# More filling products on TensorE around the arrival of x: 12, 9 and 8 in place of 3, 4 and 3

## The diff under test

Three numbers in TensorE's list: the group behind the landing of x has 12 products in place of 3, the one behind epsilon 9 in place of 4, and the one behind the transposes 8 in place of 3. The group behind the roots keeps its 3.

```diff
     pe = [
-        ('keep', 3, 'x'), ('keep', 4, 'stats1'), ('keep', 3, 'rstd1'), ('xTa',), ('xTv',), ('keep', 3, ''), ('q1', 1), ('k1', 1), ('mT',), ('k1', 0),
+        ('keep', 12, 'x'), ('keep', 9, 'stats1'), ('keep', 3, 'rstd1'), ('xTa',), ('xTv',), ('keep', 8, ''), ('q1', 1), ('k1', 1), ('mT',), ('k1', 0),
```

## The program it belongs to

```python
x = layernorm(tgt, ln1_g, ln1_b)
q, k, v = heads(x @ sa_wqkv)                       # C x 3C
wei = softmax(mask(causal, padding, q @ k.T * C ** -0.5))
result = tgt + merge(wei @ v) @ sa_wproj + sa_bproj
xq, xs = layernorm(result, ln2_g, ln2_b), layernorm(src, ln2_g, ln2_b)
k2, v2 = heads(xs @ ed_wkv)
q2 = heads(xq @ ed_wq)
result = result + merge(softmax(q2 @ k2.T * C ** -0.5) @ v2) @ ed_wproj + ed_bproj
h = relu(layernorm(tgt, ln3_g, ln3_b) @ ff_w1 + ff_b1)
return result + h @ ff_w2 + ff_b2
```

## Where the time went without the edit

| what | value |
|---|---|
| median of 3 runs | 79.9 us (79.88 to 79.95) |
| the profiled execution, its own time | 80.08 us |
| its span on the slowest core, core 0 | 78.5 us |
| span of core 2; of cores 3 to 7 | 78.2 us; 76.2 to 76.6 us |
| busy on core 0: TensorE, VectorE, ScalarE | 93%, 63%, 53% of the span |
| mean granted clock, cores 0 and 2 | 1.000 |
| core 0: warm-up from, to | 1.48, 5.05 us |
| core 0: fillers start at | 4.84, 5.87, 6.62 and 7.64 us |
| core 1: fillers start at | 4.78, 5.67, 6.42 and 7.03 us |
| core 1: idle ahead of the second, third group, of q1 | 0.56, 0.37, 0.37 us |

### Its profile

How to read it: one execution, slowest core, us unless ns; L and a number is a source line. 1 busy time by engine, 2 the same in 40 slices (tenths; PEclk the granted TensorE clock), 3 DMA queues, 4 the chain that set the end, 5 groups by cost and what they waited for, 6 DMA issues and landing times.

```text
span 78.5 us, 2050 instructions; the slowest of 8 cores (76.2 to 78.5 us)
## 1 busy us (share of the span) xinstructions
PE 72.8 (93%) x828; PEld 52.0 (66%) x828; DVE 49.7 (63%) x125; ACT 41.5 (53%) x67; POOL 10.4 (13%) x23
## 2 busy tenths in 40 slices
PE   2979999999998999999999999999999999999960
PEld 1327797777866767577775766776967776685720
DVE  3383885896993275457999994356998904423640
ACT  1500429377799991381708729455338668447100
POOL 4932004003060000600000002000000700000000
PEclk9999999999999999999999999999999999999999
DMA  0869999999940000000000000000000000020002
GB/s 0 223 167 265 309 269 303 325 295 209 295 178 0 0 0 8 0 0 0 0 8 0 4 0 0 0 0 8 0 0 8 0 0 0 0 59 8 8 0 58
DMA packets 3389, 5.91 MB, mean 75 GB/s; under 512 B 410, under 2 KB 970, under 8 KB 3380
## 3 DMA queue, kind: packets, MB, share of 16 engines
q1 hardware_dynamic: 3252, 5.66, 25.2%
q10 hardware_dynamic: 128, 0.11, 0.5%
HBM read 5.55 MB, written 0.23 MB: 74 GB/s over the span
## 4 chain that ended last, share of the span: by engine, by line
PE 78%; ACT 8%; DMA 4%; DVE 4%; issue 1%; POOL 1%; ACTq 0%
PE misc L664 34%; PE xb L789 8%; PE pvb L840 7%; PE xb L809 6%; PE misc L861 5%; PE misc L872 5%; ACT xb L448 4%; DMA tb<-x 4%; PE xb L762 3%; PE xb L802 2%; PE misc L840 2%; ACT xsT L453 1%; DVE negm L585 1%; PE misc L716 1%; DVE stats L502 1%
## 5 line engine op out<-in xcount | busy, mean ns | idle before, releaser
L490 ACT ACTIVATE prob<-xb 125x896 f32<-125x896 f32 (+1 forms) x16 | 13.8, 916 | 7.3 <-PE xb L809 6.9
L481 ACT ACTIVATE mcopy<-xb 112x1000 f32<-112x1000 f32 x6 | 6.0, 1004 | 7.4 <-PE xb L789 7.4
L404 POOL TENSOR_TENSOR rstd<-veps,mhalf 112x1 f32<-112x1 f32 (+1 forms) x6 | 4.0, 674 | 35.2 <-DVE veps L510 35.2
L623 DVE STREAM_TRANSPOSE ot<-pvb 128x512 f32<-128x512 f32 (+1 forms) x4 | 2.6, 651 | 8.2 <-PE pvb L840 5.7
L664 PE MATMUL misc<-xT,wf_sb 128*128 128x224 f32 x32 | 7.3, 362 | 0.1
L789 PE MATMUL xb<-k2t,q2z 32*112 32x250 f32 (+1 forms) x128 | 6.7, 334 | 0.2
L664 PE MATMUL misc<-wv_sb,xsT 128*125 128x256 f32 x24 | 6.6, 397 | 0.0
L664 PEld LDWEIGHTS misc<-xT,wf_sb 128*128 128x128 f32 x32 | 5.8, 190 | 0.8 <-issue 0.6
L840 PE MATMUL pvb<-prob,v 125*17 125x112 f32 (+1 forms) x208 | 6.3, 261 | 0.0
L789 PEld LDWEIGHTS xb<-k2t,q2z 32*112 32x112 f32 x128 | 4.6, 171 | 2.3 <-ACT mcopy L481 0.9
L664 PE MATMUL misc<-xsT,wk_sb 128*128 128x375 f32 x16 | 5.9, 492 | 0.0
(11 more groups left out here) (102 smaller groups left out, 124.9 us busy)
## 6 DMA issues: line engine op xcount, KB each, us to landing
wf_sb<-wf SPq DMA_DIRECT2D x8, 256.0 KB, 9.7
xs<-src SPq DMA_DIRECT2D x2, 336.0 KB
wk_sb<-wk SPq DMA_DIRECT2D x2, 256.0 KB, 7.0
wv_sb<-wv SPq DMA_DIRECT2D x2, 256.0 KB, 8.8
wq1v_sb<-wq1v SPq DMA_DIRECT2D x1, 266.5 KB, 3.7
wps_sb<-wps SPq DMA_DIRECT2D x1, 256.0 KB, 8.6
wpe_sb<-wpe SPq DMA_DIRECT2D x1, 256.0 KB, 10.2
wq_sb<-wq SPq DMA_DIRECT2D x1, 256.0 KB, 10.6
```

The source lines that it names most:

```text
L404: i = G.tensor_tensor(rstd[0:rows, w, b, 0:n], veps[0:rows, w, b, 0:n], mhalf[0:rows, 0:n], ALU.pow)
L481: act.held(A(mcopy[:, slot, :, :], xb[0:T, 2:4, 0:4 * SC], ACT.Copy), s_xf, upto(s_xf, (("max2", *s[1:]), 1))).then_inc(s_mc, 1)
L490: i = A(prob[0:n, slot_of(s, jp), :, :], xb[0:n, 2 * jp:2 * jp + 2, 0:MP * T], ACT.Exp, scale=SCALE)
```

## Timing with the edit

New time over old: 0.986, so faster.

The kernel now takes 78.97 us (median of 4 runs, 78.80 to 79.26), where it took 79.93 us (79.88 to 80.15) beside it: a ratio of 0.986, with a 95% interval of 0.983 to 0.989. It is faster by 1.4%. Forecast were 78.6 us and a range of 78.0 to 80.2.

A forecast was written before the change was run, and what follows sets the result against it. The late clock rise on cores 0 and 2 was taken to set the end. Gains of 0.84 us on q1 and about 0.3 to 0.4 each on transposes and after q1, 1.5 less 0.15, gave 78.6 us, range 78.0 to 80.2.

The forecast's parts named there:

- that 1.7 us set the end: First 9 us, TensorE: core 0's late clock rise makes it end at 78.5 us against core 1's 76.8.
- The rise moves from after 10 us to near 7: Core 0 ahead of the transposes: the added fillers remove the idle time, so the clock rises near 7 us, not after 10.
- 0.84 us comes back on q1, 0.3 to 0.4 each on the transposes and behind q1: Core 0 at full pace: 0.84 us regained on q1, about 0.3 to 0.4 each on the transposes and what follows q1.
- The transposes start 0.1 to 0.2 us late on core 0: Core 0: fillers behind x last to 5.9 us, those behind epsilon to about 6.7, delaying the transposes some 0.1 to 0.2 us.
- On a fast core the fillers hide: Fast core: 9 more take 0.5 us before a gate opening after 0.9; 5 behind the transposes, 0.3 of a 0.37 wait.
- The way to the other side: Clock rises no earlier; transposes lose 0.1 to 0.2 us, q1 up to 0.4: 80.4 us; chance of slower by over 0.2%: 0.17.

## Looking back

### Why the prediction was right, and where it was short

**The main cause.** In the profiled execution of the kernel before, two cores ran TensorE at half pace, 1.2 GHz in place of 2.4, through the transposes, q1 and part of k1: four transposes took 0.95 us there and 0.60 or 0.61 on the others. These two ended last, and the slowest set the time. In most executions one or more cores end as late (above 77.75 us, where the others have a median of 76.6). The added fillers all but remove these late cores. Over 44 executions of the kernel before, 63 of 352 core spans were late, and the executions with a late core took 80.06 us against 78.59 without. With the change it was 1 of 80, and 78.97 us. With the fillers left as they were and 10 warm-up products in place of 8 it was 0 of 80, and 78.56 us; with no filler 27 of 32, and 80.74 us. So it is work on TensorE between the first 8 warm-up products and the transposes that keeps cores from being late, whether warm-up products or fillers supply it. With 5 more fillers behind the transposes alone, 9 of 88 cores were late and no time was gained (80.10 us).

For the pace itself, the Trainium skill, "TensorE: Matmul & The Clock Gate", section "Wait — 56ns, not 53.3ns?", has start-to-start times of 106.7 ns cold (at half pace) and 55.6 ns warm (at full pace) for 128 columns. The rows here agree. With 12 products behind x alone, a core at half pace took 2.21 us for 19; less the 0.31 us of one product, that is 0.106 us for each of 18. After the change 8 warm ones took 0.61 us; less 0.217, 0.056 us for each of 7.

**Point by point.**

- *Cores 0 and 2 were at half pace although the records said 1.00, and that 1.7 us set the end.* Right for these two. After the change q1 took 1.02 us on every core, and the slowest span went from 78.5 to 77.2 us. As the general picture, a late rise is a part only: with no filler, three cores (0, 4 and 5) rose, fell again and ended at 78.0 to 78.5 us.
- *The rise moves from after 10 us to near 7.* Right on core 0: its transposes, begun at 7.29 us, took 0.55 us, the full pace. Idle time between the first two filling groups was named as what held the clock down; with that idle time kept and only the second group raised to 9, 1 of 80 cores was late. So the closing of that one gap was not needed; more products ahead of the transposes were enough.
- *0.84 us comes back on q1, 0.3 to 0.4 each on the transposes and behind q1.* Right in size: 0.84, 0.40 and, on the first k1 group (1.30 to 0.92), 0.38 us.
- *The transposes start 0.1 to 0.2 us late on core 0.* This term was too small. By the timeline they start 0.40 us later, and behind the second reciprocal root 0.98 us in place of 0.41, so the fillers held them back by 0.57 us; the root ended 0.17 us earlier in this execution, which hid a part. The fillers were priced at 0.09 us each from a short group, and take 0.106 at half pace; the 24 lasted 2.62 us.
- *On a fast core the fillers hide: 9 more take 0.5 us of a wait of 0.9, and 5 behind the transposes 0.3 of 0.37.* This is the step that failed. It was read from a core that rose with the warm-up, and there it held: core 7 starts its transposes 0.31 us behind the second root, as before. (The 5 more behind epsilon were left out of this sum; at 0.057 us each they take 0.28 us, and the wait behind them was 0.37.) But in the profile after the change cores rise at any time between the warm-up and 7 us, and whichever rises after the fillers begin pays for a part of them at half pace. In the profile after the change the transposes began 0.31 us behind the second reciprocal root on three cores, 0.41 to 0.98 us on the five others, where before it was 0.31 on the six cores at full pace. Over executions, cores that were not late went from a mean of 76.62 to 76.81 us.
- *The time.* 78.6 forecast, 78.97 measured. Core 0 came out as forecast (77.2 for 77.1 us), in part by luck, as its inputs were ready 0.17 us earlier and a part of the held-back start did not show. What was missed is that core 0 does not name the slowest of eight: in the profile core 3 was held back by its fillers (transposes 0.83 us behind the root) and core 4 had its root late (6.79 us, transposes 0.31 behind), and both ended at 77.2 us too. Over four executions the slowest span has a median of 77.4 us. With 10 warm-up products and no filler added it is 77.0, and the time 78.56 us.
- *The way to the other side, no earlier rise and 80.4 us,* did not come about.

One thing stays open. With 12 products behind x alone no core was late in 80, yet the runs took 79.83 us, since 1.7 to 3.2 us lay outside the span where it is 1.5 to 1.6 for the kernel before, the whole change, the longer warm-up and no filler. With 9 behind epsilon alone and with 8 behind the transposes alone some executions had it too, up to 3.3 and 3.0 us. No trace shows the cause, so the groups' shares of the gain are known in late cores and in spans, not in time. By the slowest spans 12 behind x alone (77.25 us) and 9 behind epsilon alone (77.3) each do as much as the whole change (77.4). Fewer than the 5 more behind epsilon were not tried.

### What to carry to other kernels

Compare the same short instructions on all cores and over several executions: here a product that lasted nearly twice as long on some cores was the clock, though the granted clock read 1.00, and with eight cores the slowest sets the time though only one core in five or six is late. Give TensorE more work between its warm-up and the first real products, and as little as possible that a real product has to queue behind: two more warm-up products gained 1.4 us, the 19 fillers 1.1 us. A filler ahead of the transposes costs 0.106 us on a core still at half pace, and a longer warm-up can hold back too (0.58 and 0.81 us behind the root on two cores of eight), but did so on fewer cores. Judge such a change by the share of late cores as well as by the median, since a kernel that meets the clock by chance has two groups of times and its median hides both.

### What the runs showed of the hardware that was not expected

- The granted clock in the records did not show a clock that had not risen yet: with no filler, a core whose q1 took 1.86 us reads 1.00 from 8 to 9 us, while a core that rose and then fell reads 0.50 with the same 1.86 us. Of the 63 late cores of the kernel before 29 had a mean clock of 1.000, and 17 one of 0.978, the mean of a core that fell in the run with no filler. The Trainium skill, "TensorE: Matmul & The Clock Gate", section "Seeing it yourself", warns that these records have been seen to be unreliable; the two cores here agree.
- The same program rises at different times on different cores: in the one execution profiled after the change, core 7 ran its first 12 fillers at full pace from 4.8 us, and core 0 ran at half pace nearly to 7 us. The Trainium skill, "TensorE: Matmul & The Clock Gate", section "What's actually happening", has the moment of the rise vary from run to run. Here it varies between the cores of one execution, and which cores are late changes from one execution to the next.
- A core can fall again after little idle time, and need not: with no filler core 4, which had risen, stood idle for 1.94 us, and again for 0.53 ahead of q1, and was at 0.50 from 8 us on. In the same execution core 1 stood idle for 1.64 us and again for 0.53, and ran its transposes (0.67 us) and q1 (1.02 us) at full pace. What tells the two apart is not shown.
